# Two-layer graph network on one core: where the scale of the second normalisation is applied

### What is the reference?

```python
deg = jnp.maximum((adj != 0).astype(jnp.float32).sum(-1), 1.0) ** (-0.5)
h = jnp.maximum(layernorm(x), 0.0)
h0 = h
for k in range(2):
    h0 = jnp.tanh(jnp.concatenate([adj @ h0, h0], axis=1) @ W[k])
x = x + h0
h = jnp.maximum(layernorm(x), 0.0)          # the second normalisation
x = x + jax.nn.relu((h - deg[:, None] * (adj @ h)) @ W + b)
```

### What was edited?

The second normalisation is taken out of the shared helper. VectorE now writes relu of the centred values, without the scale, and TensorE turns and multiplies that. The node's scale (rstd) is put on the product: VectorE multiplies the product by rstd and writes it to cat (scale_tiles), and ScalarE copies that once within cat. The places of the turns and products in TensorE's streams move for rows 7 and 0, scale_tiles stands at a place of its own in VectorE's order for each row, and ScalarE's cast of row 7's tally moves behind the tanh.

```diff
@@ -181,6 +181,7 @@
         norm_step = sem("norm_step")
         pre_ready = sem("pre_ready")
         y_ready = sem("y_ready")
+        scaled = sem("scaled")
         counted = sem("counted")
         tally_cast = sem("tally_cast")
         count_read = sem("count_read")
@@ -446,9 +447,9 @@
 
             one, two = acc[(LAST - 1) % 2], acc[(LAST - 2) % 2]
             pe.wait_ge(agg2_kept, 2 * LAST)
-            stream((1, LAST - 1, LAST), second(one, True), {1: lambda: x2_turn(LAST)})
+            stream((1, LAST - 1, LAST), second(one, True), {2: lambda: x2_turn(LAST)})
             stream((1, LAST - 2, LAST), second(two, True),
-                   {2: lambda: h2_turn(LAST), 3: lambda: g2_product(LAST)})
+                   {1: lambda: h2_turn(LAST), 2: lambda: g2_product(LAST)})
             g2_kept(LAST)
             stream((1, LAST - 1, LAST), first(one, True), {1: lambda: counts(LAST)})
             summed[LAST - 1] = pairs[0]
@@ -491,9 +492,7 @@
                         if (row, col) == (5, 1):
                             between = {2: lambda: x2_turn(0), 3: lambda: counts(0)}
                         if (row, col) == (6, 1):
-                            between = {3: lambda: h2_turn(0)}
-                        if (row, col) == (7, 1):
-                            between = {1: lambda: g2_product(0)}
+                            between = {1: lambda: h2_turn(0), 3: lambda: g2_product(0)}
                         down_column(row, col, between)
             g2_kept(0)
             for down in range(LAST):
@@ -581,7 +580,26 @@
                 for half in range(2):
                     nc.vector.tensor_tensor(y[:, half], y[:, half], x2[:, 1 - half], ALU.add).then_inc(y_ready, 1)
                 dve.wait_ge(y_ready, 2 * q + 2)
-                norm_first(NB + q, nodes_of(r))
+                i, src = NB + q, nodes_of(r)
+                nc.vector.tensor_reduce(total[:, :], src, AX.X, ALU.add).then_inc(norm_step, 1)
+                dve.wait_ge(norm_step, 6 * i + 1)
+                nc.vector.tensor_scalar(negmean[:, :], total[:, :], -1.0 / F, None, ALU.mult).then_inc(norm_step, 1)
+                dve.wait_ge(norm_step, 6 * i + 2)
+                nc.vector.tensor_tensor(by_tile(centred), src, spread(negmean[:, :]), ALU.add).then_inc(norm_step, 1)
+                dve.wait_ge(norm_step, 6 * i + 3)
+                nc.vector.tensor_scalar(node[:, :], centred[:, :], 0.0, None, ALU.max).then_inc(h_ready, 1)
+                nc.vector.tensor_tensor(by_tile(square), by_tile(centred), by_tile(centred), ALU.mult).then_inc(norm_step, 1)
+                dve.wait_ge(norm_step, 6 * i + 4)
+                nc.vector.tensor_reduce(sqsum[:, :], by_tile(square), AX.X, ALU.add).then_inc(norm_step, 1)
+                dve.wait_ge(norm_step, 6 * i + 5)
+                nc.vector.tensor_scalar(var[:, :], sqsum[:, :], 1.0 / F, EPS, ALU.mult, ALU.add).then_inc(norm_step, 1)
+
+            def scale_tiles(r):
+
+                q = LAST - r
+                dve.wait_ge(rstd_ready, NB + q + 1)
+                dve.wait_ge(prod_done, 2 * NB + q + 1)
+                nc.vector.tensor_tensor(cat_part(r, 0), by_tile(prod), spread(rstd[:, :]), ALU.mult).then_inc(scaled, 1)
 
             def take_column(down, col):
                 dve.wait_ge(pair_read, column_end[(down, col)])
@@ -651,13 +669,14 @@
 
             x2_sum(LAST)
             y_and_norm(LAST)
-            norm_last(NB)
-            count((1, LAST - 1, LAST))
+            count((1, LAST - 1, LAST), (0,))
+            scale_tiles(LAST)
+            count((1, LAST - 1, LAST), (1, 2, 3))
             take_counts(LAST)
             x2_sum(LAST - 1)
             y_and_norm(LAST - 1)
-            norm_last(NB + 1)
             take_counts(LAST - 1)
+            scale_tiles(LAST - 1)
             count((1, LAST - 2, LAST))
             take_column(LAST, LAST)
             count((1, LAST - 3, LAST))
@@ -665,10 +684,11 @@
             x2_sum(LAST - 2)
             y_and_norm(LAST - 2)
             take_column(LAST - 1, LAST - 1)
-            norm_last(NB + 2)
             take_counts(LAST - 2)
             take_column(LAST, LAST - 1)
-            count((1, LAST - 3, LAST - 1))
+            count((1, LAST - 3, LAST - 1), (0, 1))
+            scale_tiles(LAST - 2)
+            count((1, LAST - 3, LAST - 1), (2, 3))
             count((1, LAST - 3, LAST - 2))
             for r in range(LAST - 3, 0, -1):
                 x2_sum(r)
@@ -677,19 +697,19 @@
                     if r == 1 and i == 0:
                         y_and_norm(1)
                         take_column(2, 2)
-                        norm_last(NB + LAST - 1)
                         take_counts(1)
                     elif r == 1 and i < 4:
                         take_column(row, col)
+                        if i == 2:
+                            scale_tiles(1)
                     elif i == 0:
                         count((1, row, col), (0,))
                         y_and_norm(r)
-                        count((1, row, col), (1,))
-                        norm_last(NB + LAST - r)
-                        count((1, row, col), (2, 3))
+                        count((1, row, col), (1, 2, 3))
                     elif i == 1:
                         take_counts(r)
                         count((1, row, col))
+                        scale_tiles(r)
                     elif col > row:
                         count((1, row, col))
                         for block in pending:
@@ -699,10 +719,11 @@
                         x2_sum(0)
                         y_and_norm(0)
                         take_column(5, 1)
-                        norm_last(NB + LAST)
                         take_counts(0)
                     elif (row, col) in ((6, 1), (7, 1)):
                         take_column(row, col)
+                        if row == 6:
+                            scale_tiles(0)
                     else:
                         for block in pending[:-1]:
                             take_column(*block)
@@ -780,7 +801,8 @@
 
             for r in range(LAST, -1, -1):
                 q = LAST - r
-                cast_tally(r)
+                if r < LAST:
+                    cast_tally(r)
                 act.wait_ge(pre_ready, 2 * NB + 2 * q + 2)
                 act.wait_ge(turned_done, 2 * NB + 2 * q)
                 nc.scalar.activation(act_t[:, :], pre[:, :], ACT.Tanh).then_inc(act_ready, 1)
@@ -788,10 +810,11 @@
                     for half in range(2):
                         lo, hi = half * F, (half + 1) * F
                         nc.scalar.copy(partial[lo:hi, r, :], acc[r % 2][half][lo:hi, :]).then_inc(agg3_kept, 1)
+                if r == LAST:
+                    cast_tally(r)
                 keep_feats(NB + q)
-                act.wait_ge(prod_done, 2 * NB + q + 1)
-                keep_cat(r, 0)
-                keep_cat(r, 2 * F)
+                act.wait_ge(scaled, q + 1)
+                nc.scalar.copy(cat_part(r, 2 * F), cat_part(r, 0)).then_inc(cat_kept, 2)
 
         @block.gpsimd
         def _(pool):
```

### What does the profiler show before the change?

The page is one execution under the profiler, slowest core; times in us unless marked ns, Lnnn a source line. Parts: engine busy times, 40 slices in busy tenths (PEclk is TensorE's granted clock), DMA queues, the critical chain, the costliest instruction groups (busy, mean ns, idle before and its releaser), DMA issues.

```text
span 1417.0 us, 12149 instructions
## 1 busy us (share of the span) xinstructions
PE 1399.0 (99%) x4944; PEld 549.8 (39%) x4944; DVE 765.7 (54%) x770; ACT 79.9 (6%) x135; POOL 40.3 (3%) x25
## 2 busy tenths in 40 slices
PE   6999999999999999999999999999999999999998
PEld 3433333433433343444433444344343333333333
DVE  5323533634925384965955976738357514645234
ACT  2210000000000000000011011000000000000000
POOL 2100000000000000000000000000000000000020
PEclk9999999999999999999999999999999999999999
DMA  9999999999988996973977798989989999999998
GB/s 367 420 421 422 421 421 422 421 396 396 421 368 324 408 422 253 422 306 145 423 310 301 312 421 355 412 343 403 403 333 410 411 422 421 420 421 422 419 422 343
DMA packets 77144, 542.07 MB, mean 383 GB/s; under 512 B 9376, under 2 KB 9632, under 8 KB 11552
## 3 DMA queue, kind: packets, MB, share of 16 engines
q1 hardware_dynamic: 76176, 541.10, 92.8%
q10 hardware_dynamic: 912, 0.20, 0.1%
HBM read 539.16 MB, written 2.10 MB: 382 GB/s over the span
## 4 chain that ended last, share of the span: by engine, by line
PE 95%; DMA 4%; DVE 0%; ACT 0%; POOL 0%; issue 0%; POOLq 0%
PE acc L224 61%; PE side L224 29%; DMA ring<-in_adj 4%; PE turned L276 2%; PE prod L282 1%; PE side L306 1%; PE turned L316 1%; PE acc L392 1%; DMA xres<-in_x 0%; PE prod L291 0%; POOL rstd L807 0%; DVE pre L573 0%; DVE act_t L525 0%; DVE pre L515 0%; DVE centred L513 0%
## 5 line engine op out<-in xcount | busy, mean ns | idle before, releaser
L224 PE MATMUL acc<-ring,cat 128*128 128x512 f32 (+1 forms) x2784 | 920.1, 596 | 2.3 <-DMA ring<-in_adj 1.7
L539 DVE SCALAR_TENSOR_TENSOR tally<-ring,tally 128x1024 uint8<-128x1024 f32 x504 | 617.2, 1225 | 91.8 <-DMA ring<-in_adj 60.6
L224 PEld LDWEIGHTS acc<-ring,cat 128*128 128x128 f32 (+1 forms) x2784 | 359.5, 164 | 529.3 <-issue 520.5
L224 PE MATMUL side<-ring,cat 128*64 128x512 f32 (+1 forms) x1696 | 423.7, 595 | 0.4 <-DMA ring<-in_adj 0.4
L224 PEld LDWEIGHTS side<-ring,cat 128*64 128x64 f32 (+1 forms) x1696 | 144.0, 144 | 262.2 <-issue 258.1
L595 DVE TENSOR_TENSOR partial<-partial,side 128x512 f32<-128x512 f32 x34 | 23.3, 686 | 154.4 <-PE side L224 154.4
L807 POOL TENSOR_TENSOR rstd<-var,minus_half 128x8 f32<-128x8 f32 x16 | 28.9, 1808 | 1307.3 <-DVE var L519 1307.3
L573 DVE TENSOR_TENSOR pre<-acc,partial 64x512 f32<-64x512 f32 x16 | 11.0, 689 | 86.0 <-PE acc L224 85.7
L561 DVE TENSOR_TENSOR partial<-acc,partial 64x512 f32<-64x512 f32 x10 | 6.9, 689 | 87.3 <-PE acc L224 87.1
L536 DVE TENSOR_SCALAR tally<-ring 128x1024 uint8<-128x1024 f32 x8 | 5.6, 694 | 66.2 <-DMA ring<-in_adj 66.1
L764 ACT ACTIVATE act_t<-pre 128x512 f32<-128x512 f32 x8 | 5.0, 629 | 571.8 <-DVE pre L553 571.8
(11 more groups left out here) (60 smaller groups left out, 202.1 us busy)
## 6 DMA issues: line engine op xcount, KB each, us to landing
ring<-in_adj SPq DMA_DIRECT2D x512, 1024.0 KB, 14.4
xres<-in_x SPq DMA_DIRECT2D x8, 256.0 KB, 16.0
out<-xres SPq DMA_DIRECT2D x7, 256.0 KB, 18.3
out<-xres SPq DMA_DIRECT2D x2, 128.0 KB, 1.7
w<-in_w ACTq DMA_DIRECT2D x6, 16.0 KB, 9.0
w<-in_w ACTq DMA_DIRECT2D x2, 32.0 KB, 6.8
bias<-in_b ACTq DMA_DIRECT2D x1, 32.0 KB, 12.0
```

What stands on the lines that cost most here:

```text
L224: return nc.tensor.matmul(out, weights, ring[:, n % RING, s, half * HALF:(half + 1) * HALF], start=start, stop=False, skip_group_check=True)
L539: nc.vector.scalar_tensor_tensor(out=tally[:, row], in0=tile_in, scalar=0.0, in1=tally[:, row], op0=ALU.not_equal, op1=ALU.add).then_inc(c ...
```

### How fast was the old version?

| | before |
|---|---|
| median of 3 runs | 1419.84 us |
| the profiled execution, its time | 1418.87 us |
| its span in the trace | 1417.0 us |
| TensorE (PE) busy | 1399.0 us, 99% |
| VectorE (DVE) busy | 765.7 us, 54% |
| ScalarE (ACT) busy | 79.9 us, 6% |
| GpSimd (POOL) busy | 40.3 us, 3% |
| DMA, mean over the span | 383 GB/s |
| PE busy between 760 and 1400 us | 640 of 640 us |
| PE on the chain that ended last | 95% of the span |

### What was expected?

TensorE, busy 99% of the span, was taken to bound the kernel: 1419.84 + 7.3 (stop) + 2.3 (slower pace) = 1429.4 us, or 1427.1 if the pace holds. Predicted 1429 us, with 1425 to 1432 holding it 8 times in 10.

### Did it help?

Slower: a run takes 0.66% more time than it did.

The kernel became slower: 1429.12 us, the median of six runs (1428.49 to 1429.72), against 1419.91 us for six runs of the kernel before (1418.87 to 1420.47). The ratio is 1.0066, 95% interval 1.0056 to 1.0076, so 9.2 us. The profiled execution has a span of 1426.7 us, where it was 1417.0.

The account below looks back on a forecast made before the run.

Parts of the forecast that it names:

- That TensorE bounds the kernel and a stop adds in full: Between 760 and 1400 us TensorE is never idle, so a wait put into its queue there lengthens the kernel by itself.
- The way to the other side: Later stretches are paced by transfers, which gain a lead during the stop: about 1419.5 us; within 0.2% given 8%.
- The chain and the 7.3 us: Row 6's scaling delays VectorE's counting 8.3 us, then ScalarE's cast; less 0.97 us to spare, TensorE stands 7.3 at counts(5).
- The slower pace, 2.3 us: Behind the stop at counts(5), the two chunks take some 1.7 us more each if slowed; 2.3 us put for it.
- That the other stages add nothing: At block rows other than 6, VectorE finds the product done when it comes to the scaling; nothing added.
- What the change could have brought: VectorE loses its 1.75 us wait for the scale ahead of the second stage's normalised tile; nothing on TensorE waited for that.

### Why was the prediction right, with one term too large in the trace?

**Main cause.** VectorE's instructions are done in order, and the change put the scaling of block row 6, which needs a product that TensorE issues only in the next stream, ahead of the counting of block (5, 7), which needs nothing. VectorE stood 9.69 us, the counting of row 5 ended 8.6 us later, ScalarE's cast followed late, and TensorE stood 7.31 us at the counts in the middle of a stretch in which it had not been idle at all. With the scaling of row 6 put behind that counting and all else of the change kept, the kernel took 1419.53 us, the time of before (1419.68). With that wait alone put into the old kernel, it took 1429.52 us.

**That TensorE bounds the kernel and a stop adds in full: held.** The prediction took every us of TensorE's idleness between 760 and 1400 us as lost. Stop and pace took 8.99 us of the 9.7 by which the two traces differ, and the medians differ by 9.2. The way to the other side that it named, that later stretches are paced by the transfers and give the stop back, did not come: behind the stop TensorE shows no wait for a transfer until the last column, and the one there, 0.6 us of its weight loads, came on top (0.35 us of the 9.7).

**The chain and the 7.3 us: held.** The prediction had VectorE's counting start 8.3 us late, and subtracted 0.97 us of slack that the cast had ahead of the counts. The trace has a stop of 7.31 us. The times of day are some 0.4 us later than forecast (counting at 793.54 instead of 793.2, counts at 826.03 instead of 825.6), as TensorE itself was 0.36 us later in that execution already ahead of the stop.

**The slower pace, 2.3 us: the mechanism held, the size was too large in the trace.** The prediction took it from the start of the kernel, where eight matmuls had taken 3.68 us instead of 1.94, and charged more than one of the two chunks behind the counts with it. Measured were 1.60 us (5.25 instead of 3.65 us for both chunks), as the clock was back at 1.00 before the second was through. It is not a constant: with the wait alone in the old kernel the same term was 2.27 us, and behind the idle start of the kernel the same eight matmuls took 3.68 us in the traces before and after the change but 1.94 us in those of five variants run afterwards. The traced execution is also the fastest of the six of the changed kernel; four others have a mean granted clock of 0.996 instead of 0.998 and took 0.35 to 1.23 us longer, so the term may have been larger in them, which no trace shows. That the forecast, 1429.4 us, came so near to the median is in part luck. That idleness is its cause was shown by filling the stop with eight matmuls that nothing reads: the granted clock stayed at 1.00 and the 16 matmuls behind took 3.65 us. In the Trainium skill, the page "TensorE: Matmul & The Clock Gate", section "Loop structure matters more than you think", describes a TensorE that waits for transfers between its matmuls and then runs them at the lower clock. The trace agrees, with another thing waited for: behind 7.31 us of waiting for ScalarE the granted clock was 0.50.

**That the other stages add nothing: held, but the reason given failed at row 7.** The prediction had every other scaling find its product done. In the trace after, VectorE waits in front of scalings for 11.8 us in all, 9.69 at row 6 and 2.13 at row 7; the other six found their product done, and behind the wait at row 7 TensorE does not stop.

**What the change could have brought: nothing, as forecast.** It takes away VectorE's wait for the scale ahead of the turned tile, 7.6 us over the eight rows, and TensorE was not waiting for that tile. The one wait of TensorE that went with it, 0.46 us ahead of the turn of row 7, is too small to show. With the scaling of row 6 one place later, the ratio to the old kernel is 1.0000 (0.9990 to 1.0009).

### What carries over to other kernels?

When an operation is moved behind a result of another engine, read at what time of the trace that result is made, and put the operation in its engine's order only where that time has passed. Here an operation that waited 9.69 us held up the counting behind it, which had nothing to do with it; follow such work to the next thing the bottleneck needs from it, and subtract the slack there. The stop of TensorE cost its length, 7.31 us, and then some time at the lower clock, 1.60 us in the trace; in the old kernel with the wait alone it was 6.63 and 2.27 us.

### What did the hardware show that was not expected?

The loss behind a stop is not in proportion to its length: 1.60 us behind a stop of 7.31 us in the changed kernel, 2.27 us behind one of 6.63 in the old kernel with the wait alone. The clock shows why. By an estimate from the mean granted clocks of the stretches, it had been at 0.50 for about 3.2 us in the first and 1.9 us in the second when TensorE went on, and it stayed there for another 3.6 and 4.9 us, in which the matmuls ran slowly. So in these two traces the price depended on how much of the low clock fell into the stop itself, and could not be read from the stop's length.

In the run with 44 transposes in the stop, only 2.34 us stayed empty, and in the traced execution the clock still fell, to a mean of 0.54 from 828 to 830 us, when the streams had already gone on for about a microsecond at 1.00; its 16 matmuls took 5.35 us. The four runs of that kernel spread over 3.8 us, those of the changed kernel over 1.2.
